# Expert stage of a two-layer model: one weight transfer per expert, both token halves always loaded, second writes waited for one later, the final sum on three engines

### Which function is being tuned?

```python
x2 = layernorm(x, ln2_g, ln2_b).reshape(B * S, H)
T = B * S
E = wr.shape[1]                      # 64
C = CAP_FACTOR * (T * TOP_K // E)    # 256 rows for each expert
probs = jax.nn.softmax(x2 @ wr, axis=-1)
gate_v, gate_i = jax.lax.top_k(probs, TOP_K)      # TOP_K = 2
gate_v = gate_v / jnp.sum(gate_v, axis=-1, keepdims=True)
...
buf = jnp.zeros((E, C, H), x2.dtype).at[ef, posc].add(tok)
h = jax.nn.gelu(jnp.einsum('ech,ehf->ecf', buf, w1) + b1[:, None, :])
y = jnp.einsum('ecf,efh->ech', h, w2) + b2[:, None, :]
ys = y[ef, posc] * (gf * keep)[:, None]
moe_out = ys.reshape(T, TOP_K, H).sum(axis=1).reshape(B, S, H)
return x + moe_out
```

### What does the change do?

The three weight arrays of an expert lie side by side in one array, with b2 already repeated for all partitions, and come by one transfer. The rows of both halves are always loaded, so SyncE needs neither the mask nor a branch, and the row buffer is not zeroed. GpSimd waits for a second write ahead of the next one, and tells VectorE every second expert of those that are in. The residual addition moves from VectorE to GpSimd, in eight pieces inside the loop. In the final sum VectorE adds the first result, ScalarE scales the second, and GpSimd adds it.

```diff
--- before.py
+++ after.py
@@ -1467,18 +1467,20 @@
     W_LAG = 6
     BITS = 16
     WORDS = E1 // BITS
+    W_COLS = FFN + NM * H + H
 
     with Stage(nc, k, "rt_") as st:
         sb, sem = st.sb, st.sem
         gate = sb("gate", [P, NT, 2], F32)
         mask = sb("mask", [P, WORDS], I32)
-        w1 = sb("w1", [P, W_SLOTS, FFN], F32)
-        w2 = sb("w2", [P, W_SLOTS, NM, H], F32)
-        b2 = sb("b2", [P, W_SLOTS, H], F32)
+        w_all = sb("w_all", [P, W_SLOTS, W_COLS], F32)
+        w1 = w_all[:, :, 0:FFN]
+        w2 = w_all[:, :, FFN:FFN + NM * H].rearrange("p s (m c) -> p s m c", c=H)
+        b2 = w_all[:, :, FFN + NM * H:W_COLS]
         b1 = sb("b1", [P, E1, NM], F32)
         xe = sb("xe", [P, X_SLOTS, HALVES, ROW], F32)
         w_in = [sem(f"w_in{i}") for i in range(W_SLOTS)]
-        b1_in, xe_set, mask_ready = sem("b1_in"), sem("xe_set"), sem("mask_ready")
+        b1_in, mask_ready = sem("b1_in"), sem("mask_ready")
         masks = {}
 
         def load_masks(eng):
@@ -1493,9 +1495,7 @@
 
         def load_weights(sp, e):
             s = e % W_SLOTS
-            sp.dma_start(w1[:, s], d["moe_w1"][e]).then_inc(w_in[s], 16)
-            sp.dma_start(w2[:, s].rearrange("p m c -> p (m c)"), d["moe_w2"][e]).then_inc(w_in[s], 16)
-            sp.dma_start(b2[:, s], d["moe_b2"][e:e + 1, :].to_broadcast([P, H])).then_inc(w_in[s], 16)
+            sp.dma_start(w_all[:, s], d["moe_w"][e]).then_inc(w_in[s], 16)
 
         with Stage(nc, k, "rt_") as st2:
             sb, sem = st2.sb, st2.sem
@@ -1550,7 +1550,6 @@
                     for e in range(W_SLOTS):
                         load_weights(sp, e)
                     sp.dma_start(b1[:], d["moe_b1"]).then_inc(b1_in, 16)
-                    load_masks(sp)
 
                 @block.gpsimd
                 def _(pool):
@@ -1672,8 +1671,6 @@
                     chain.do(dve.tensor_reduce(words[:], above[:].rearrange("p (w b) -> p w b", b=BITS), AXX, ALU.add))
                     dve.tensor_copy(mask[:], words[:]).then_inc(mask_ready, 1)
 
-                    dve.memset(xe[:], 0.0).then_inc(xe_set, 1)
-
                 @block.scalar
                 def _(act):
                     def logits(act, j):
@@ -1739,7 +1736,8 @@
             hid_done, hid_kept = sem("hid_done"), sem("hid_kept")
             y_done, y_kept = sem("y_done"), sem("y_kept")
             got = [sem(f"got{g}") for g in range(NG)]
-            summed, dve_chain, stored = sem("summed"), sem("dve_chain"), k.stored
+            residual_ready, second_scaled, first_added = sem("residual_ready"), sem("second_scaled"), sem("first_added")
+            summed, stored = sem("summed"), k.stored
             buf_v = buf.rearrange("(e p t) c -> e p t c", p=P, t=HALVES)
 
             def load_results(eng, g):
@@ -1753,17 +1751,12 @@
             with nc.Block() as block:
                 @block.sync
                 def _(sp):
-                    sp.wait_ge(xe_set, 1)
                     for e in range(E1):
                         if e >= X_SLOTS:
                             sp.wait_ge(x_kept, e - X_SLOTS + 1)
                         s = e % X_SLOTS
-                        with sp.If(has_second(sp, e)):
-                            sp.dma_start(xe[:, s].rearrange("p t c -> p (t c)"),
-                                         buf_v[e].rearrange("p t c -> p (t c)")).then_inc(x_in[s], 16)
-                        with sp.Else():
-                            sp.dma_start(xe[:, s, 0, :], buf_v[e][:, 0, :]).then_inc(x_in[s], 16)
-
+                        sp.dma_start(xe[:, s].rearrange("p t c -> p (t c)"),
+                                     buf_v[e].rearrange("p t c -> p (t c)")).then_inc(x_in[s], 16)
                         w = e - W_LAG + W_SLOTS
                         if e >= W_LAG and w < E1:
                             sp.wait_ge(y_kept, e - W_LAG + 1)
@@ -1778,10 +1771,16 @@
 
                 @block.gpsimd
                 def _(pool):
-                    second_count = pool.alloc_register("second_count")
-                    pool.reg_mov(second_count, 0)
+                    begun, held = pool.alloc_register("begun"), pool.alloc_register("held")
+                    pool.reg_mov(begun, 16)
+                    pool.reg_mov(held, 16)
                     pool.wait_ge(k.buf_cleared, 16 * k.CLEARS)
                     for e in range(E1):
+                        if e >= 4 and e % 2 == 0:
+                            pool.wait_ge(second_write, held)
+                            pool.sem_inc(second_out, 2)
+                        if e >= 2 and e % 2 == 0:
+                            pool.reg_mov(held, begun)
                         pool.wait_ge(y_kept, e + 1)
                         s = e % X_SLOTS
 
@@ -1792,15 +1791,28 @@
                                                     oob_is_err=False).then_inc(done, 16)
 
                         write(0, y_out[s])
-                        with pool.If(has_second(pool, e)):
+                        if e == 0:
                             write(1, second_write)
-                            pool.reg_add(second_count, second_count, 16)
-                            pool.wait_ge(second_write, second_count)
-                        pool.sem_inc(second_out, 1)
+                        else:
+                            with pool.If(has_second(pool, e)):
+                                pool.wait_ge(second_write, begun)
+                                pool.reg_add(begun, begun, 16)
+                                write(1, second_write)
+                        if e % X_SLOTS == X_SLOTS - 1:
+                            tiles = slice(GT * (e // X_SLOTS), GT * (e // X_SLOTS) + GT)
+                            pool.tensor_tensor(hres[:, tiles], hres[:, tiles], xa[:, tiles],
+                                               ALU.add).then_inc(residual_ready, 1)
+                    pool.wait_ge(second_write, begun)
+                    pool.sem_inc(second_out, 4)
+                    for g in range(NG):
+                        tiles = slice(GT * g, GT * g + GT)
+                        pool.wait_ge(first_added, g + 1)
+                        pool.wait_ge(second_scaled, g + 1)
+                        pool.tensor_tensor(hres[:, tiles], hres[:, tiles], y_got[:, tiles, 1, :],
+                                           ALU.add).then_inc(summed, 1)
 
                 @block.vector
                 def _(dve):
-                    chain = Chain(dve, dve_chain)
                     for e in range(E1 + 2):
                         if e < E1:
 
@@ -1824,15 +1836,13 @@
                             dve.tensor_tensor(ye[:, f % X_SLOTS], k.ps[6 + f % 2][:, 0:CAP].rearrange("p (t c) -> p t c", c=H),
                                               b2[:, f % W_SLOTS, None, :].to_broadcast([P, HALVES, H]),
                                               ALU.add).then_inc(y_kept, 1)
-                    chain.do(dve.tensor_tensor(hres[:], hres[:], xa[:], ALU.add))
                     for g in range(NG):
                         dve.wait_ge(got[g], 16)
-                        for c in range(2):
-                            for n in range(GT * g, GT * g + GT):
-                                chain.step(dve.scalar_tensor_tensor(hres[:, n, :], y_got[:, n, c, :], gate[:, n, c:c + 1],
-                                                                    hres[:, n, :], ALU.mult, ALU.add))
-                            chain.wait()
-                        dve.sem_inc(summed, 1)
+                        dve.wait_ge(residual_ready, g + 1)
+                        for n in range(GT * g, GT * g + GT):
+                            last = dve.scalar_tensor_tensor(hres[:, n, :], y_got[:, n, 0, :], gate[:, n, 0:1],
+                                                            hres[:, n, :], ALU.mult, ALU.add)
+                        last.then_inc(first_added, 1)
 
                 @block.scalar
                 def _(act):
@@ -1847,6 +1857,11 @@
                                            ACT.Gelu_apprx_tanh, bias=b1[:, e, m:m + 1]).then_inc(hid_kept, 1)
                     for g in range(1, NG, 2):
                         load_results(act, g)
+                    for g in range(NG):
+                        act.wait_ge(got[g], 16)
+                        for n in range(GT * g, GT * g + GT):
+                            last = act.activation(y_got[:, n, 1, :], y_got[:, n, 1, :], ACT.Copy, scale=gate[:, n, 1:2])
+                        last.then_inc(second_scaled, 1)
 
                 @block.tensor
                 def _(pe):
@@ -1878,7 +1893,7 @@
                             turn(e)
                         if 1 <= e <= E1:
                             pe.wait_ge(x_kept, e)
-                            pe.wait_ge(w_in[(e - 1) % W_SLOTS], 16 * 3 * ((e - 1) // W_SLOTS + 1))
+                            pe.wait_ge(w_in[(e - 1) % W_SLOTS], 16 * ((e - 1) // W_SLOTS + 1))
                             with pe.If(has_second(pe, e - 1)):
                                 up(e - 1, 2)
```

(6 more changed lines are left out.)

### What does the profiler show before the change?

The page is one execution under the profiler, slowest core; times in us unless marked ns, Lnnn a source line. Parts: engine busy times, 40 slices in busy tenths (PEclk is TensorE's granted clock), DMA queues, the critical chain, the costliest instruction groups (busy, mean ns, idle before and its releaser), DMA issues. The chain is left out here.

```text
span 1351.3 us, 17067 instructions
## 1 busy us (share of the span) xinstructions
PE 958.5 (71%) x5303; PEld 573.3 (42%) x5303; DVE 809.7 (60%) x2388; ACT 555.5 (41%) x961; POOL 367.5 (27%) x407
## 2 busy tenths in 40 slices
PE   2488317993989735379999999999964201999970
PEld 1264305772577633212333333333243201989870
DVE  3354972268644468268998989999447830433345
ACT  1233214133421107305666666676643101765540
POOL 7731420411422142320000000000002774443550
PEclk9999997697578877758999999999895555999995
DMA  2100021003700001950033033110017100898706
GB/s 57 53 26 0 0 96 51 1 1 113 340 0 1 1 8 48 172 109 2 1 49 48 2 49 48 29 22 2 2 28 272 32 17 23 261 291 263 221 17 190
DMA packets 75056, 99.53 MB, mean 74 GB/s; under 512 B 14463, under 2 KB 48496, under 8 KB 73930
## 3 DMA queue, kind: packets, MB, share of 16 engines
q1 hardware_dynamic: 66218, 87.71, 23.9%
q0 software_dynamic: 6624, 8.44, 2.2%
q10 hardware_dynamic: 2112, 2.10, 0.5%
HBM read 72.67 MB, written 30.74 MB: 77 GB/s over the span
## 5 line engine op out<-in xcount | busy, mean ns | idle before, releaser
L1239 DVE TENSOR_REDUCE att_maxes<-psum 128x1 f32<-128x512 f32 x512 | 324.8, 684 | 32.9 <-PE psum L1362 29.2
L1326 ACT ACTIVATE att_probs<-psum 128x1024 f32<-128x1024 f32 x256 | 248.4, 1021 | 141.9 <-PE psum L1381 140.0
L1362 PE MATMUL psum<-att_k,att_q 96*128 96x512 bf16 x512 | 186.9, 404 | 10.2 <-DVE att_vv L1233 9.8
L1381 PE MATMUL psum<-att_q,att_k 99*128 99x512 bf16 x512 | 154.8, 386 | 1.2 <-DMA att_q<-max_dram 0.9
L1394 PE MATMUL psum<-att_probs,att_vv 128*32 128x512 f32 x1024 | 137.1, 608 | 0.6 <-ACT att_probs L1326 0.6
L1846 ACT ACTIVATE moe_he<-psum,rt_b 128x256 f32<-128x256 f32 x256 | 102.1, 475 | 60.0 <-PE psum L1866 59.6
L1362 PEld LDWEIGHTS psum<-att_k,att_q 96*128 96x128 bf16 x512 | 49.8, 98 | 178.7 <-DVE att_maxes L1239 126.0
L1790 POOL DMA_INDIRECT y_dram<-moe_ye,moe_dest x79 | 81.0, 1025 | 108.6 <-issue 64.6
L1212 POOL TENSOR_SCALAR att_neg_max<-att_row_max 128x16 f32<-128x16 f32 x16 | 4.1, 254 | 349.0 <-DVE att_row_max L1246 349.0
L1866 PE MATMUL psum<-moe_xe_t,rt_w 128*128 128x128 f32 (+1 forms) x512 | 83.4, 307 | 3.4 <-DVE moe_xe_t L1817 2.9
L1824 DVE TENSOR_TENSOR moe_ye<-psum,rt_b 128x256 f32<-128x256 f32 x64 | 27.2, 424 | 97.8 <-PE psum L1872 87.6
(11 more groups left out here) (294 smaller groups left out, 1657.6 us busy)
## 6 DMA issues: line engine op xcount, KB each, us to landing
rt_w<-in_moe_w SPq DMA_DIRECT2D x128, 256.0 KB, 4.6
buf_dram<-xa SPq DMA_DIRECT2D x4, 2048.0 KB, 15.5
terms_dram<-att_terms SPq DMA_DIRECT2D x16, 384.0 KB, 5.6
att_q<-terms_dram SPq DMA_DIRECT2D x48, 128.0 KB, 4.5
att_k<-terms_dram SPq DMA_DIRECT2D x48, 128.0 KB, 7.3
ffn_tv_w<-in_tv_w SPq DMA_DIRECT2D x2, 2048.0 KB
y_dram<-xa SPq DMA_DIRECT2D x2, 2048.0 KB, 25.8
rt_b<-in_moe_b SPq DMA_DIRECT2D x64, 64.0 KB, 5.1
```

Of the source, the lines that this page charges most:

```text
L1239: dve.reduce_max(maxes[:, w % 2, i % MAXES:i % MAXES + 1], spare_bank(n)[:], AXX).then_inc(bank_freed, 1)
L1326: act.activation(probs[:, t % P_SLOTS, :], pair, ACT.Exp, scale=DH ** -0.5).then_inc(exp_done, 1)
L1362: pe.matmul(take_bank(n)[:], q6[0:ROWS, slot, h, qt * P:(qt + 1) * P], k6[0:ROWS, slot, h, half * GC:(half + 1) * GC], start=True, stop=Tr ...
L1381: last = pe.matmul(k.ps[t % 2 * 2 + j][:], k6[0:ROWS + 3, slot, h, kt * P:(kt + 1) * P], q6[0:ROWS + 3, slot, h, qh * GC:(qh + 1) * GC], s ...
```

### What were the times without the change?

| | |
|---|---|
| median of three runs | 1351.04 us (1350.74 to 1353.31) |
| profiled execution, span | 1351.3 us |
| TensorE busy | 958.5 us (71%) |
| VectorE busy | 809.7 us (60%) |
| ScalarE busy | 555.5 us (41%) |
| GpSimd busy | 367.5 us (27%) |
| indirect writes of the experts' outputs | 79, 81.0 us |

### Did it help?

The kernel now needs 1.2% less time.

The changed kernel takes 1335.99 us (median of 4 runs, 1332.89 to 1342.03) against 1351.64 us before: a ratio of 0.9884, 95% interval 0.9858 to 0.9910, so 15.7 us less. The profiled executions span 1333.5 and 1351.3 us.

A forecast was written before the change was run, and what follows sets the result against it. Limits taken in turn: TensorE in mid-loop, with DMA engines 93% busy, then GpSimd's waits for second writes late in the loop. Gains of 4 + 8 + 2.7, about 15 us, gave 1336 us, range 1329 to 1344.

The forecast's parts named there:

- The loop: Expert loop: of VectorE's 10.3 us of waits for GpSimd's count and a write, 4 us come back.
- The feared 3.2 MB of extra rows: Expert loop: 49 experts' extra rows, 12 us, delay it and gains are lost: 1360 us; chance of slower 0.04.
- The wait before the loads: Last expert's output to the gathers: 13.6 us becomes 5 to 6 without backlog and VectorE's large addition, 8 us less.
- The sum: Final sum of eight groups: 19.52 us on VectorE becomes 16.8 us when split, ScalarE's share slowest, 2.7 us less.
- The end: From the final sum's last addition to the program's end: the forecast had no term here.

### Why the prediction came true in the time and not in all its terms

The time, 1336 us forecast and 1335.99 measured, came out through two errors of 4 to 5 us that cancel, so that it was hit so closely is luck. In the profiled executions the stage became 16.3 us shorter (207.6 to 191.3): 8.7 in the expert loop, 8.9 between the last expert's output and the loads of the results, and 2.9 in the final sum, less 4.1 at the end of the program. The forecast was 4 + 8 + 2.7 and nothing at the end.

**The main cause of the gain is that GpSimd no longer waits for each second write (that of the second half of an expert's rows) directly after issuing it.** With these waits alone put back into the changed kernel the ratio to the kernel before was 1.0028 (0.9997 to 1.0058), where the changed kernel has 0.9884: all of the gain was gone. With this part alone in the kernel before it was 0.9942 (0.9916 to 0.9969), about half of the gain. In the loop the wait reached TensorE through VectorE, which may not overwrite an output slot before its writes are in: such waits of VectorE were 10.3 us before and 1.0 after. The chain of waits of the kernel before shows it (the work of the loop followed back, at each step to what released it; start us, us, what):

```profile
1240.33 6.15 DMA y_dram<-moe_ye,moe_dest
...
1248.76 5.21 DMA y_dram<-moe_ye,moe_dest
...
1254.98 4.52 DMA y_dram<-moe_ye,moe_dest
...
1259.58 0.42 DVE moe_ye L1824
...
1261.02 1.67 PE psum L1866 x8
```

Two second writes are waited for one after the other, then VectorE waits for a write that GpSimd could issue only behind them, and TensorE waits for VectorE. From 1150 to 1298 us landing output writes were 15.7% of this chain before, and 31.3% with the waits put back; in the changed kernel they do not appear in it.

**The loop: direction right, term too small (4 us forecast, 8.7 measured).** The failed step was to give the fewer transfers no gain of their own in the loop. To let only 4 of VectorE's 10.3 us of waits come back was about right for the wait alone: with the deferral alone the loop became 4.2 us shorter, 162.5 us, as 8.3 us of these waits went and VectorE's waits for TensorE grew by 4.2. The chain now ran through SyncE's four issues for each expert and rows that landed late. With the transfers put back into the changed kernel the loop took 161.5 us, against 158.0 with both parts; so in these traces, of one execution each, the transfers give 3.5 to 4.5 us. The trace of the kernel before held this limit too: the 2.0 us for which TensorE was idle from 1200 to 1250 us, which the prediction named beside GpSimd's waits, were waits for late rows (0.58 and 1.47 us). Without the deferral the fewer transfers made no difference that can be told (ratio 0.9976, 0.9946 to 1.0005): in that run TensorE had no pause from 1160 to 1250 us and then lost time to GpSimd, being busy for 5.27 us of the next 10. So the runs fit two limits: with only one of them lifted, part of what that gives is lost to the other. Whether the fewer issues or the larger packets gave the transfers' part was not separated.

The wait also cost clock, which the prediction did not price; this is part of what the deferral gave back. Busy time by stretch of the kernel before:

```profile
1255.00:1260.00 5.00, 3.08 (x28) 2.84 (x26) 0.74 (x3) 2.70 (x8) 3.87 (x4) 1.00 0.85 280
1260.00:1265.00 5.00, 3.98 (x21) 3.98 (x22) 2.01 (x11) 1.68 (x4) 1.44 (x2) 0.66 0.72 188
```

TensorE was busy for 3.08 of 5 us, and in the next 5 us the mean granted clock was 0.66, between the 2.4 GHz of 1.00 and the 1.2 GHz of 0.50: 21 products in 3.98 us, where the other stretches of 5 us from 1220 to 1270 us, but for the one of the stall, hold 36 to 48. With the deferral alone the granted clock was 1.00 in every stretch of 10 us from 1150 to 1300 us. With the waits put back into the changed kernel it was 0.79, 0.87 and 0.83 in the three from 1250 to 1280 us.

**The feared 3.2 MB of extra rows cost nothing that shows.** The prediction's way to a slower kernel was 12 us of them delaying the loop. From 1150 to 1275 us the DMA engines moved 34.12 MB in 29,616 packets at 273 GB/s before, and 37.58 MB in 16,997 packets at 301 GB/s after:

```profile
DMA packets 29616, 34.12 MB, mean 273 GB/s; under 512 B 4455, under 2 KB 16939, under 8 KB 29588
...
DMA packets 16997, 37.58 MB, mean 301 GB/s; under 512 B 3236, under 2 KB 10429, under 8 KB 16969
```

Larger packets carried the extra bytes. No run has the extra rows without the merged weights, so a cost of theirs under the gain of the merging stays open. The Trainium skill, "DMA: Bandwidth & Descriptors", section "Why small descriptors are slow (HBM only)", states a fixed overhead for each packet; the two rates point the same way, though packet size was not varied alone here.

**The wait before the loads: right, 8 us forecast and 8.9 measured** (13.6 to 4.7 us). It has two parts, GpSimd's backlog of writes and VectorE's large residual addition. With the deferral alone it was 7.7 us, and one of GpSimd's last writes still took 4.03 us beside that addition of 4.42 us. With the addition moved to GpSimd and the waits put back it was 9.5 us, and no write took over 1.00 us. With both, as in the changed kernel, 4.7 us were left.

**The sum: the right length for the wrong reason.** Forecast were 16.8 us, bound by ScalarE at 0.48 us a scaling; the additions took 16.9 us (1309.71 to 1326.60). ScalarE needed only 0.39 us a scaling and was through at 1321.3 us, so it was not the limit. VectorE and GpSimd took turns: GpSimd began an addition every 2.06 us, 1.30 us of work and 0.75 us of waiting for VectorE, and VectorE's operations took 560 ns in the mean, up to 1354 ns, against 347 ns before. The Trainium skill, "SBUF — State Buffer", section "Who interferes with whom", states that a VectorE instruction with two inputs in SBUF contends with a GpSimd instruction that reads SBUF; this trace agrees, 1354 ns for an operation beside an addition of 1.30 us.

**The end: missed.** It was taken for granted that the last store ends the program. Now GpSimd's last instruction is also the last addition, and its drain ended the program 4.3 us behind the last store (1333.2 against 1328.9 us). So the sum on three engines brought nothing that shows in the time: with the sum on VectorE alone the kernel took 1335.56 us. With the last two groups left to VectorE the drain lay under the stores, and from the loads to the end it took 25.0 us and not 28.6.

### What carries over to other kernels?

Where one engine issues writes that free another's buffers, wait for a write when its slot or its counter is needed, not where it is issued; and expect the next limit in line, here the issues or the packets of the loads, to take part of the gain. Before work is given to an engine at the very end of a program, look at how long that engine's drain lasts behind its last instruction. Two engines that slow each other share the work of a sum only in part: read the cadence, not the single durations.

### What was not expected of the hardware?

GpSimd's drain ended 6.6 us behind its last addition (1326.60 to 1333.2). In all eight kernels measured here it ended 6.5 to 6.7 us behind GpSimd's last instruction of this stage, whether that was an addition or an indirect write; in the kernel before, the sum hid it. The length that the trace gives to a drain is not this time, as a drain begins while the engine still works: one of 14.8 us in an earlier stage ended 0.1 us behind GpSimd's last addition. At the ends of the other stages of the kernel before the drain ended 5.5 and 6.6 us behind GpSimd's last work in the two where GpSimd had issued indirect transfers, and at most 0.2 us in the three where it had issued none. That fits the indirect transfers as the reason, even when the last of them is long past (1302.60 us in the kernel after), but no run takes them away; what sets the length stays open.

An indirect write of GpSimd, 0.97 us as a rule, took 5.20, 4.03 and 4.09 us in the three traces where it began during VectorE's one addition of 128 x 4096 elements, and ended 0.8 to 0.9 us behind that addition. In the five traces where the addition had moved, no write took over 1.00 us.
